# Window attention of a four-layer kernel: its instructions shared out anew between TensorE, VectorE, ScalarE and GpSimd

## The chip, the cores and the metric

The kernel runs on the 8 cores of one Trainium2 chip. Each core takes one of the four images in full through the attention stage and half of its channels in the stages after; no core waits for another. The metric is the device time in microseconds of the slowest core. Each core has a matrix engine (TensorE, PE in the profile), VectorE (DVE), ScalarE (ACT) and GpSimd (POOL), which work through their own queues of instructions in order and meet only by semaphores. Loads and stores go through SyncE's DMA queue (SP). SBUF is the on-chip memory; PSUM, in eight banks of 512 fp32 columns, takes TensorE's results. GpSimd's instructions here all have their operands in SBUF.

## The reference

Four residual layers on x of shape (4, 32, 64, 64), each on a normalization per channel. Only the first is touched by the change:

```python
x = roll(gn(x), (-4, -4))                     # shifted windows of 8 x 8
q, k, v = split(einsum('bchw,oc->bohw', x, qkv_w))   # 4 heads of 8
attn = einsum('wnqd,wnkd->wnqk', q, k) * 8 ** -0.5 + bias + mask
out = einsum('wnqk,wnkd->wnqd', softmax(attn), v)
x = x0 + roll(einsum('bchw,oc->bohw', out, proj_w) + proj_b, (4, 4))
```

Then follow a 3x3 convolution with quantized inputs and outputs, an up- and downsampling filter, and a deformable convolution; none of their code differs.

## The kernel before

The 128 partitions hold four quarters (row bands of 16) of an image by 32 channels, so that each core has 16 windows in a partition's quarter: two rows (r = 0, 1) of eight windows. `attention_layer` treats them as eight pairs of windows, j = 0 to 7; pairs 0 to 3 are row 0, pairs 4 to 7 row 1. `LAST` is 7. The order of each engine's work is written out by hand in its block; there is no scheduler.

Ahead of the pairs, the normalized rows R0 and R1 are projected to keys and queries. Keys are spread by head (`RK`: the keys of each head with the other heads' channels put to zero, by a multiplication with a mask column), queries scaled and copied (`LQ`). Row 0 goes in three portions (`FRONT`: windows 0 and 1, 2 and 3, 4 to 7), which serve pair 0, pair 1, and pairs 2 and 3. Row 1 is projected whole, its keys copied to `Ks1` and spread from there.

For each pair: TensorE makes the scores in `S0` or `S1`, two banks each, by turns (`scores`, L646). VectorE adds the bias table out of PSUM into `X` (L451, `add_bias`), takes the maximum of each group of 64 (L457), and the maximum is subtracted: by GpSimd in pairs 1 to 6 (L397), by VectorE itself in pairs 0 and 7 (L461), which are done in two pieces, one for each window (`pieces_of`). ScalarE takes exponentials (L564), TensorE transposes into `T0`, `T1` (L655), ScalarE copies them to `PT` (L574), TensorE multiplies with the values `Vm` and sums the exponentials (`values`, L673, L677) into bank `O`, for the last window `V`. VectorE takes the reciprocal of the sums (L479) and multiplies (L484, `divide`) into `On`. `divide` of pair j - 3 stands behind the maximum of pair j, so VectorE runs three pairs behind itself there. TensorE's loop has, for j: the scores of pair j + 2, the transposes of j, and the sums of j - 1.

The values come from `project_v` (L621), into bank O for row 0 and V for row 1, and are copied piecewise into `Vm`, by ScalarE for row 0 (L583), by VectorE for row 1 (L510). Output projections (`project_out`, L695) go into V for row 0, and into S0, S1 for row 1 in three pieces (windows 0 to 3, 4 to 6, 7); VectorE adds them to the residual x (`add_rows`, L489), takes statistics (L493), and places these for the next normalization (L149), with which the stage ends. GpSimd further builds three bias tables with masks (L389), normalizes row 1 (L384), and prepares the next stage (`prepare`, L197 to L204).

## Time and profile before

| | us |
|---|---|
| median of 3 runs (range) | 164.73 (164.48 to 165.1) |
| the profiled execution | 164.63 |
| its span, first to last instruction | 162.2 |
| busy in the span: TensorE, VectorE, ScalarE, GpSimd | 140.6, 121.0, 71.9, 27.7 |

The cores' spans are 162.2 or 162.1 us on six cores and 160.9 on cores 2 and 6, with mean granted TensorE clocks of 0.977 to 0.981 and 0.987 to 0.988. Core 0 is shown unless another is named.

```profile
## 2 busy tenths in 40 slices
PE   6989779689887988999998999999987999999530
...
DVE  6799985999997597582886364553678999969563
ACT  3157784545661046422493645333019663550001
POOL 1097463255700000410000000000000000035000
PEclk9999978999999999999999999999999999999995
DMA  4996000000000000000000000000000004250001
```

Each digit is the busy share of one fortieth of the span (4.05 us) in tenths. The attention stage takes the first thirteen or so. In a row of the timeline the first number is the start, the second the busy time from the first to the last of the merged instructions, then engine, line, operation, output and inputs, shapes and count; in brackets the idle time ahead of it and what ended it.

### The profile page before, as it was taken

How to read it: one execution, taken by the hardware profiler on the slowest of the kernel's cores; microseconds unless marked ns; L12 is line 12 of the kernel's file. 1: busy time of each engine (PE TensorE's matmuls, PEld its weight loads, DVE VectorE, ACT ScalarE, POOL GpSimd, SP SyncE). 2: the span in 40 equal slices, each digit the busy share in tenths (PEclk: the TensorE clock that was granted, in tenths of full speed). 3: DMA queues.
4: the chain of work that ended last, by engine and by line, in shares of the span. 5: the costliest groups of instructions: out<-in, count | busy, mean ns of one | idle time of the engine just before them, and what ended most of it. 6: DMA issues, size and time to landing. Idle time of an engine off the chain costs nothing. (4 is left out here: it accounts for less than half of the span.)

```text
span 162.2 us, 4299 instructions; the slowest of 8 cores (160.9 to 162.2 us)
## 1 busy us (share of the span) xinstructions
PE 140.6 (87%) x1808; PEld 91.3 (56%) x1808; DVE 121.0 (75%) x246; ACT 71.9 (44%) x151; POOL 27.7 (17%) x33
## 2 busy tenths in 40 slices
PE   6989779689887988999998999999987999999530
PEld 6965467476766874633675667667783332334420
DVE  6799985999997597582886364553678999969563
ACT  3157784545661046422493645333019663550001
POOL 1097463255700000410000000000000000035000
PEclk9999978999999999999999999999999999999995
DMA  4996000000000000000000000000000004250001
GB/s 118 211 273 176 0 0 6 0 4 0 4 6 0 4 0 0 4 4 0 0 0 4 2 0 4 0 4 0 0 0 16 25 3 54 41 35 0 0 0 65
DMA packets 3857, 4.31 MB, mean 27 GB/s; under 512 B 1152, under 2 KB 3008, under 8 KB 3840
## 3 DMA queue, kind: packets, MB, share of 16 engines
q1 hardware_dynamic: 3840, 4.05, 11.5%
q8 instruction: 14, 0.23, 0.5%
q14 instruction: 3, 0.02, 0.0%
HBM read 3.13 MB, written 0.26 MB: 21 GB/s over the span
## 5 line engine op out<-in xcount | busy, mean ns | idle before, releaser
L937 PE MATMUL pair<-xs,w1s 96*32 96x256 f32 (+1 forms) x216 | 15.9, 451 | 0.3 <-DVE xs L826 0.3
L1095 ACT ACTIVATE z<-pair,bias 128x138 f32<-128x138 f32 x32 | 9.4, 378 | 13.3 <-PE pair L1134 13.3
L1051 DVE COPY g<-pair 74x512 f32<-74x512 f32 x8 | 5.5, 687 | 11.9 <-PE pair L1154 11.9
L1258 POOL TENSOR_TENSOR sums<-sums,lifted 128x512 f32<-128x512 f32 x1 | 1.3, 1280 | 74.6 <-DVE lifted L1339 74.6
L397 POOL TENSOR_TENSOR X<-X,mx 128x1024 f32<-128x1024 f32 x6 | 11.4, 1903 | 14.4 <-DVE mx L457 14.4
L937 PEld LDWEIGHTS pair<-xs,w1s 96*32 96x32 f32 x216 | 6.9, 110 | 9.2 <-issue 5.4
L574 ACT ACTIVATE PT<-T 128x512 f32<-128x512 f32 x16 | 8.8, 594 | 7.4 <-PE T L655 7.4
L655 PE MATMUL T<-ident,X 128*128 128x128 f32 x64 | 9.0, 280 | 3.5 <-ACT X L564 3.5
L1153 PE MATMUL pair<-dm,z 128*74 128x64 f32 x128 | 11.3, 235 | 0.0
L191 PE MATMUL pair<-ident 128*128 128x128 f32 x86 | 11.2, 281 | 0.0
L564 ACT ACTIVATE X<-X 128x1024 f32<-128x1024 f32 (+1 forms) x10 | 8.9, 888 | 5.3 <-POOL X L397 3.7
L185 ACT ACTIVATE root<-mv,eps 128x1 f32<-128x1 f32 x4 | 1.2, 296 | 21.9 <-DVE mv L170 21.9
L1153 PEld LDWEIGHTS pair<-dm,z 128*74 128x74 f32 x128 | 9.8, 146 | 1.9 <-issue 1.7
L191 PEld LDWEIGHTS pair<-ident 128*128 128x128 f32 x86 | 10.1, 192 | 0.9 <-issue 0.8
L655 PEld LDWEIGHTS T<-ident,X 128*128 128x128 f32 x64 | 6.8, 141 | 6.3 <-ACT X L564 5.1
L457 DVE TENSOR_REDUCE mx<-X 128x16 f32<-128x1024 f32 (+1 forms) x10 | 10.1, 1006 | 0.3
L451 DVE TENSOR_TENSOR X<-S,table 128x1024 f32<-128x1024 f32 (+1 forms) x10 | 10.0, 1002 | 0.3 <-PE S L646 0.2
L673 PE MATMUL O<-PT,Vm 128*32 128x128 f32 x120 | 6.7, 298 | 2.9 <-DVE On L484 2.5
L646 PE MATMUL S<-RK,LQ 32*64 32x256 f32 x128 | 8.7, 387 | 0.6 <-DVE RK L439 0.6
L479 DVE RECIPROCAL inv<-O 128x128 f32<-128x128 f32 (+1 forms) x8 | 7.2, 900 | 2.6 <-PE O L677 2.6
L918 ACT ACTIVATE tg<-pair,magic 128x256 f32<-128x256 f32 (+1 forms) x9 | 4.9, 546 | 9.0 <-PE pair L937 8.9
L191 PE MATMUL T<-warm_in 128*128 128x128 f32 x38 | 6.5, 345 | 1.5 <-DVE warm_in L404 1.5
(205 smaller groups left out, 301.6 us busy)
## 6 DMA issues: line engine op xcount, KB each, us to landing
xw<-in_xw SPq DMA_DIRECT2D x2, 256.0 KB, 3.8
x<-in_x SPq DMA_DIRECT2D x1, 512.0 KB, 7.2
masks<-in_masks SPq DMA_DIRECT2D x1, 384.0 KB, 6.5
spread_y<-head_tanh SPq DMA_DIRECT2D x1, 256.0 KB
own_mask<-head_sig SPq DMA_DIRECT2D x8, 32.0 KB, 3.7
out<-y SPq DMA_DIRECT2D x2, 128.0 KB, 1.8
w3p<-in_w3p SPq DMA_DIRECT2D x1, 192.0 KB
w3m<-in_w3m SPq DMA_DIRECT2D x1, 192.0 KB
```

The lines of the kernel that those rows point to most:

```text
L191: nc.tensor.matmul(bank[:, 0:P], operand, operand, start=True, stop=True)
L397: nc.gpsimd.tensor_tensor(groups(X[j % DEEP]), groups(X[j % DEEP]), spread_out(mx[j % DEEP]), ALU.subtract).then_inc(s["d_pool"], 1)
L451: nc.vector.tensor_tensor(dst, src, bias, ALU.add).then_inc(s["added"], 1)
L457: nc.vector.tensor_reduce(per_group(mx[j % DEEP], w), groups(X[j % DEEP], w), AX_X, ALU.max).then_inc(s["mx_ready"], 1)
L479: nc.vector.reciprocal(inverse, total).then_inc(s["inv_ready"], 1)
L564: nc.scalar.activation(groups(X[j % DEEP], w), groups(X[j % DEEP], w), ACT.Exp).then_inc(s["e_ready"], 1)
L574: nc.scalar.activation(PT[j % 2][w][:, :, :], T[w][:, :, :], ACT.Copy).then_inc(s["t_copied"], 1)
L646: last = nc.tensor.matmul(S[j % 2][TOK * b:TOK * b + TOK, half, NH * TOK * w:NH * TOK * (w + 1)], LQ[r][part, first + w, :], RK[r][part, f ...
L655: last = nc.tensor.transpose(T[w][:, g, :], X[j % DEEP][:, g // 2, at:at + P], ident[:, :])
L937: last = nc.tensor.matmul(acc[half][g][C * b:C * b + C, columns], wts[:, 3 * g + row, :], xs[:, b, rows.start + row:rows.stop + row, :].re ...
L1095: nc.scalar.activation(dst, src, ACT.Prelu, bias=bias, alpha=SLOPE).then_inc(s["z_ready"], 1)
L1153: nc.tensor.matmul(sums[:, H * own:H * (own + 1)], z[c % 2][k][:, a, at], dm[:, :], start=own == 0, stop=False)
```

## The change

All edits are in `attention_layer`:

- Pair 0's two windows are scored into S0 and S1, each signalled by itself; pair j > 0 uses `S[(j + 1) % 2]`.
- Key spreads: VectorE keeps the first portion of row 0; the other two go from GpSimd and VectorE to ScalarE, straight from PSUM (`spread_front`). Of row 1's four heads ScalarE keeps one, GpSimd takes three.
- All differences are GpSimd's. Its third masked table comes after pair 3's difference.
- TensorE projects row 0's values behind the transposes of pair 0, and row 1's behind the sums of pair 1; ScalarE copies both, behind the exponentials of pairs 1 and 3.
- The sums of pair 6 go to S1's first bank, those of pair 7 to O and to S1's second bank; TensorE's order in the last pair is split by window.
- ScalarE copies the projection of row 0, and the first piece of row 1's, from PSUM to R0 and R1; GpSimd adds these to x, the first ahead of `prepare`, the other behind it. VectorE's first statistics stand ahead of pair 7's divisions.
- The scaling of row 1's queries moves behind pair 2's maximum; `inv` has two buffers; the last output piece goes to V.

```diff
-        OUT_BANKS = [[V[:, :]] * 2, [S[0][:, 0, :], S[0][:, 1, :], S[1][:, 0, :]]]
+        OUT_BANKS = [[V[:, :]] * 2, [S[0][:, 0, :], S[0][:, 1, :], V[:, :]]]
+        OUT_COPIES = {(0, 0): R[0][:, :, :].rearrange("p w q -> p (w q)"), (1, 0): R[1][:, :, :].rearrange("p w q -> p (w q)")}
...
+        def sums_bank(j, w):
+
+            return S[1][:, 0, :] if j == LAST - 1 else S[1][:, 1, :] if (j, w) == (LAST, 1) else O[:, :]
+
...
+        def scores_of(j, w):
+
+            return by_window(S[w] if j == 0 else S[(j + 1) % 2], w)
+
+        def scored_through(j, w):
+
+            return 1 + w if j == 0 else j + 2
...
+            for j in range(LAST):
+                for w in pieces_of(j):
+                    subtract(j, w)
+                if j < 3:
+                    spread_keys(j)
+                if j == 3:
+                    shifted_table(NVARIANT - 2)
+            for w in range(2):
+                subtract(LAST, w)
...
+            def add_rows(r, i, copied):
+                pool.wait_ge(s["out_copied"], copied)
+                for half in range(r + 1):
+                    for dst, src in residual_pieces(r, half, i):
+                        nc.gpsimd.tensor_tensor(dst, src, dst, ALU.add).then_inc(s["x_pool"], 1)
+
+            pool.wait_ge(x_loaded, 16)
+            add_rows(0, 0, 1)
             prepare(nc, pool, keep)
+            add_rows(1, 0, 2)
...
+                after(dve, s["normed"], count - 2)
...
-            def statistics(i, first, rows, added):
-                dve.wait_ge(s["x_added"], added)
+            def statistics(i, first, rows, by_pool, by_dve):
+                dve.wait_ge(s["x_pool"], by_pool)
+                after(dve, s["x_added"], by_dve)
...
-                if j == 3:
-                    dve.wait_ge(s["v_done"], 2)
-                    dve.wait_ge(s["v_zero"], 2)
-                    for odd, i in VALUE_PIECES:
-                        nc.vector.tensor_copy(*value_piece(1, odd, i)).then_inc(s["v_dve"], 1)
             for w in range(2):
                 add_bias(LAST, w)
                 maximum(LAST, w)
-                subtract(LAST, w)
                 divide(LAST - 3 + w, None, LAST - 2 + w)
-            dve.wait_ge(x_loaded, 16)
-            dve.wait_ge(s["proj_done"], 2)
-            add_rows(0, 0)
-            statistics(0, SHIFT, WS, NADD)
             divide(LAST - 1, None, LAST)
-            dve.wait_ge(s["proj_done"], 3)
-            add_rows(1, 0)
+            statistics(0, SHIFT, WS, 3, 0)
             for w in range(2):
                 divide(LAST, w, LAST + 1 + w)
+            dve.wait_ge(x_loaded, 16)
             for i in range(1, 3):
                 dve.wait_ge(s["proj_done"], 3 + i)
                 add_rows(1, i)
-            statistics(1, RQ - SHIFT, SHIFT, NADD + 2 + 2 + 2)
-            statistics(2, 0, SHIFT, NADD + 2 + 2 + 4)
+            statistics(1, RQ - SHIFT, SHIFT, 4, 2 + 2)
+            statistics(2, 0, SHIFT, 5, 2 + 4)
...
+            def spread_front(i):
+                act.wait_ge(s["k_done"], i + 1)
+                act.wait_ge(s["masks_set"], 2)
+                for h in range(NH):
+                    dst, keys, only = keys_for(bank_windows(KEY_BANKS[i], FRONT[i]), 0, FRONT[i], h)
+                    nc.scalar.activation(dst, keys, ACT.Identity, scale=only).then_inc(s["k_act"], 1)
...
+            def copy_values(r):
+                act.wait_ge(s["v_zero"], r + 1)
+                act.wait_ge(s["v_done"], r + 1)
+                for odd, i in VALUE_PIECES:
+                    nc.scalar.activation(*value_piece(r, odd, i), ACT.Copy).then_inc(s["v_act"], 1)
+
...
+            exps(0, 0)
+            copy_keys()
+            exps(0, 1)
+            for w in range(2):
+                copy_t(0, w)
+            spread_keys(3)
+            for j in range(1, LAST):
+                exps(j, None)
+                if j == 1:
+                    copy_values(0)
+                if j == 3:
+                    copy_values(1)
...
+            exps(LAST, 0)
+            copy_t(LAST, 0)
+            act.wait_ge(s["proj_done"], 2)
+            nc.scalar.activation(OUT_COPIES[0, 0], V[:, :], ACT.Copy).then_inc(s["out_copied"], 1)
+            exps(LAST, 1)
+            copy_t(LAST, 1)
+            act.wait_ge(s["proj_done"], 3)
+            nc.scalar.activation(*(a.rearrange("p (h c) -> p h c", h=2)[:, :, 0:SHIFT * WS * 4] for a in (OUT_COPIES[1, 0], OUT_BANKS[1][0])), ACT.Copy)\
...
+                    pe.wait_ge(s["k_act"], 2 * NH)
                     pe.wait_ge(s["q_copied"], 3)
                 if j == NW // 2:
-                    pe.wait_ge(s["k_act"], NH)
+                    pe.wait_ge(s["k_act"], 2 * NH + 1)
+                    pe.wait_ge(s["k_pool"], NH - 1)
                     pe.wait_ge(s["q_row"], 1)
+                if j == 1:
+                    pe.wait_ge(s["added"], pieces_through(0, 0))
...
-                last.then_inc(s["s_done"], 1)
+                    if j == 0 or w == 1:
+                        last.then_inc(s["s_done"], 1)
...
+                if j < LAST - 1:
+                    after(pe, s["normed"], j)
+                elif (j, w) == (LAST, 0):
+                    pe.wait_ge(s["normed"], LAST - 1)
+                else:
+                    pe.wait_ge(s["added"], pieces_through(LAST - 1, None))
...
-            pe.wait_ge(s["v_loaded"], 16)
-            pe.wait_ge(s["k_spread"], 2 * NH)
-            project_v(0)
             scores(1)
             pe.wait_ge(s["r_pool"], 1)
             project(1, range(NW), wk, V, s["k_done"])
 
-            for j in range(NPAIR):
+            for j in range(LAST):
                 if j + 2 < NPAIR:
                     scores(j + 2)
...
-                    pe.wait_ge(s["k_copied"], 2)
+                    pe.wait_ge(s["v_loaded"], 16)
+                    project_v(0)
+                    pe.wait_ge(s["k_copied"], 1)
                     project(1, range(NW), wq, V, s["q_done"])
-                if j == 1:
-                    pe.wait_ge(s["q_row"], 1)
-                    project_v(1)
...
+                if j == 2:
+                    pe.wait_ge(s["q_row"], 1)
+                    project_v(1)
+            transposes(LAST, 0)
+            for w in range(2):
+                values(LAST - 1, w)
+            values(LAST, 0)
+            transposes(LAST, 1)
             project_out(1, 0, LAST - 1)
-            for w in range(2):
-                values(LAST, w)
+            values(LAST, 1)
```

Where the order of the queues moves, at three places. VectorE, from the first key spread to pair 1 (`X0` to `X2` are the score buffers, `mx` the maxima), before:

```order
L439 TENSOR_SCALAR RK0<-O,consts 128x2x64 [waits k_done]
L439 TENSOR_SCALAR RK0<-O,consts 128x2x64 x3
L451 TENSOR_TENSOR X0<-S0,table 128x2x256 [waits s_done,bias_loaded]
L457 TENSOR_REDUCE mx0<-X0 128x2x4 [waits added]
L461 TENSOR_TENSOR X0<-X0,mx0 128x2x256 [waits mx_ready]
L451 TENSOR_TENSOR X0<-S0,table 128x2x256 [waits s_done,bias_loaded]
L457 TENSOR_REDUCE mx0<-X0 128x2x4 [waits added]
L461 TENSOR_TENSOR X0<-X0,mx0 128x2x256 [waits mx_ready]
L451 TENSOR_TENSOR X1<-S1,table 128x1024 [waits s_done]
L457 TENSOR_REDUCE mx1<-X1 128x16 [waits added]
L503 TENSOR_SCALAR LQ1<-V 128x512 [waits q_done]
```

and now:

```order
L462 TENSOR_SCALAR RK0<-T0,consts 128x2x64 [waits k_done]
L462 TENSOR_SCALAR RK0<-T0,consts 128x2x64 x3
L472 TENSOR_TENSOR X0<-S0,table 128x2x256 [waits s_done,bias_loaded]
L476 TENSOR_REDUCE mx0<-X0 128x2x4 [waits added]
L472 TENSOR_TENSOR X0<-S1,table 128x2x256 [waits s_done,bias_loaded]
L476 TENSOR_REDUCE mx0<-X0 128x2x4 [waits added]
L472 TENSOR_TENSOR X1<-S0,table 128x1024 [waits s_done]
L476 TENSOR_REDUCE mx1<-X1 128x16 [waits added]
L472 TENSOR_TENSOR X2<-S1,table 128x1024 [waits s_done]
L476 TENSOR_REDUCE mx2<-X2 128x16 [waits added]
L517 TENSOR_SCALAR LQ1<-V 128x512 [waits q_done]
```

The second spread and both differences of pair 0 are gone from between, the pairs' adds follow each other, and row 1's queries (LQ1) stand one pair later.

VectorE again, pair 7 and behind it (`inv` the reciprocals, `On` the normalized output, `x` the residual), before:

```order
L451 TENSOR_TENSOR X1<-S1,table 128x2x256 [waits t_done,s_done]
L457 TENSOR_REDUCE mx1<-X1 128x2x4 [waits added]
L461 TENSOR_TENSOR X1<-X1,mx1 128x2x256 [waits mx_ready]
L479 RECIPROCAL inv<-O 128x128 [waits pv_done]
L484 TENSOR_TENSOR On<-O,inv 128x256 [waits proj_done,inv_ready]
L451 TENSOR_TENSOR X1<-S1,table 128x2x256 [waits t_done,s_done]
L457 TENSOR_REDUCE mx1<-X1 128x2x4 [waits added]
L461 TENSOR_TENSOR X1<-X1,mx1 128x2x256 [waits mx_ready]
L479 RECIPROCAL inv<-O 128x128 [waits pv_done]
L484 TENSOR_TENSOR On<-O,inv 128x256 [waits proj_done,inv_ready]
L489 TENSOR_TENSOR x<-V,x 128x7x8x8 [waits proj_done,x_loaded]
L489 TENSOR_TENSOR x<-V,x 128x8x4 x2
```

and now:

```order
L472 TENSOR_TENSOR X1<-S0,table 128x2x256 [waits t_done,s_done,table_ready]
L476 TENSOR_REDUCE mx1<-X1 128x2x4 [waits added]
L494 RECIPROCAL inv1<-O 128x128 [waits normed,pv_done]
L499 TENSOR_TENSOR On<-O,inv1 128x256 [waits proj_done,inv_ready]
L472 TENSOR_TENSOR X1<-S0,table 128x2x256 [waits t_done,s_done,table_ready]
L476 TENSOR_REDUCE mx1<-X1 128x2x4 [waits added]
L494 RECIPROCAL inv0<-O 128x128 [waits normed,pv_done]
L499 TENSOR_TENSOR On<-O,inv0 128x256 [waits proj_done,inv_ready]
L494 RECIPROCAL inv1<-S1 128x128 [waits normed,pv_done]
L499 TENSOR_TENSOR On<-S1,inv1 128x256 [waits proj_done,inv_ready]
L509 BN_STATS stats1<-x 128x6 [waits x_pool]
```

The differences and the first three adds to x are gone, the sums of pair 6 are read from S1, and the first statistics wait for GpSimd (`x_pool`).

GpSimd, from the first table to pair 5's and pair 3's difference (`RK1` row 1's spread keys), before:

```order
L389 TENSOR_TENSOR table<-masks,table 128x256 [waits masks_loaded,bias_loaded]
L389 TENSOR_TENSOR table<-masks,table 128x256 x2
L374 TENSOR_TENSOR RK0<-Ks0,consts 128x4x64 [waits k_copied,masks_set]
L374 TENSOR_TENSOR RK0<-Ks0,consts 128x4x64 x3
L397 TENSOR_TENSOR X1<-X1,mx1 128x1024 [waits mx_ready,table_ready]
L397 TENSOR_TENSOR X2<-X2,mx2 128x1024 [waits mx_ready]
L397 TENSOR_TENSOR X0<-X0,mx0 128x1024 [waits mx_ready]
L397 TENSOR_TENSOR X1<-X1,mx1 128x1024 [waits mx_ready]
L397 TENSOR_TENSOR X2<-X2,mx2 128x1024 [waits mx_ready]
L397 TENSOR_TENSOR X0<-X0,mx0 128x1024 [waits mx_ready]
```

and now:

```order
L389 TENSOR_TENSOR table<-masks,table 128x256 [waits masks_loaded,bias_loaded]
L389 TENSOR_TENSOR table<-masks,table 128x256
L393 TENSOR_TENSOR X0<-X0,mx0 128x2x256 [waits mx_ready,masks_set]
L393 TENSOR_TENSOR X0<-X0,mx0 128x2x256 [waits mx_ready]
L385 TENSOR_TENSOR RK1<-Ks1,consts 128x8x64 [waits k_copied]
L393 TENSOR_TENSOR X1<-X1,mx1 128x1024 [waits mx_ready]
L385 TENSOR_TENSOR RK1<-Ks1,consts 128x8x64 [waits k_copied]
L393 TENSOR_TENSOR X2<-X2,mx2 128x1024 [waits mx_ready]
L385 TENSOR_TENSOR RK1<-Ks1,consts 128x8x64 [waits k_copied]
L393 TENSOR_TENSOR X0<-X0,mx0 128x1024 [waits mx_ready]
L389 TENSOR_TENSOR table<-masks,table 128x256
```

Pair 0's differences come in, the spreads are now row 1's and stand between the differences of pairs 0 to 3, and the third table is later.

## Rows read from the trace of the kernel before

**Rows 1.** Waits, 8 to 56 us, core 0: engine, line, waited for, total us, times, longest.

```profile
POOL X L397 <- DVE mx L457: 14.4, 6, 6.0
...
DVE inv L479 <- PE O L677: 2.6, 2, 2.3
...
DVE x L489 <- PE S L695: 0.9, 2, 0.4
...
DVE X L451 <- PE S L646: 0.3, 1, 0.3
```

**Rows 2.** Timeline (start us, busy us) of VectorE; its group of differences, busy, mean ns.

```profile
9.95 1.11 DVE L439 TENSOR_SCALAR RK<-O,consts 128x128 f32<-128x128 f32 x4
...
L461 DVE TENSOR_TENSOR X<-X,mx 128x512 f32<-128x512 f32 x4 | 3.0, 740 | 0.1
```

**Rows 3.** Timeline of VectorE, pairs 3 to 5.

```profile
25.95 0.96 DVE L479 RECIPROCAL inv<-O 128x128 f32<-128x128 f32 x1 [2.27 <-PE O L677]
...
27.28 1.77 DVE L510 COPY Vm<-V 64x256 f32<-64x256 f32 x4
...
29.08 1.23 DVE L451 TENSOR_TENSOR X<-S,table 128x1024 f32<-128x1024 f32 x1
...
32.80 1.21 DVE L451 TENSOR_TENSOR X<-S,table 128x1024 f32<-128x1024 f32 x1
```

**Rows 4.** Timeline of VectorE, last pair and end of the stage.

```profile
45.02 0.69 DVE L461 TENSOR_TENSOR X<-X,mx 128x512 f32<-128x512 f32 x1
...
45.63 0.95 DVE L479 RECIPROCAL inv<-O 128x128 f32<-128x128 f32 x1
...
46.95 0.81 DVE L489 TENSOR_TENSOR x<-V,x 128x448 f32<-128x448 f32 x3
...
49.73 0.48 DVE L489 TENSOR_TENSOR x<-S,x 128x128 f32<-128x128 f32 x2
...
52.69 0.42 DVE L489 TENSOR_TENSOR x<-S,x 128x96 f32<-128x96 f32 x2 [0.43 <-PE S L695]
...
54.65 0.23 DVE L149 TENSOR_TENSOR placed<-stats,consts 128x72 f32<-128x72 f32 x1
```

**Rows 5.** Timeline of ScalarE.

```profile
13.23 1.58 ACT L583 ACTIVATE Vm<-O 64x256 f32<-64x256 f32 x4 [0.57 <-PE O L621]
...
17.88 1.33 ACT L557 ACTIVATE RK<-Ks,consts 128x512 f32<-128x512 f32 x2
```

**Rows 6.** GpSimd: line L374, groups of all stages by form, two timeline rows.

```profile
L374 POOL TENSOR_TENSOR RK<-Ks,consts x4: 607/610/1060, 12.4 to 14.5; 128x256 f32<-128x256 f32 x4
...
L397 POOL TENSOR_TENSOR X<-X,mx 128x1024 f32<-128x1024 f32 x6 | 11.4, 1902 | 14.4 <-DVE mx L457 14.4
...
L384 POOL TENSOR_SCALAR R<-xw,mv,rstd 128x512 f32<-128x512 f32 x1 | 2.2, 2242 | 6.7 <-DVE rstd L172 6.7
...
L1258 POOL TENSOR_TENSOR sums<-sums,lifted 128x512 f32<-128x512 f32 x1 | 1.3, 1281 | 74.6 <-DVE lifted L1339 74.6
...
40.89 1.18 POOL L197 MEMSET pad<- 128x1296 f32 x1
...
43.11 0.40 POOL L204 TENSOR_SCALAR gains<-vecs 128x1 f32<-128x1 f32 x2
```

**Rows 7.** Timeline of TensorE.

```profile
10.09 1.09 PE L646 MATMUL S<-RK,LQ 32*64 32x256 f32 x16 [0.55 <-DVE RK L439]
...
21.27 1.81 PE L655 MATMUL T<-ident,X 128*128 128x128 f32 x8 [2.07 <-ACT X L564]
...
44.67 0.41 PE L677 MATMUL O<-PT,same_head 128*32 128x64 f32 x16
```

**Rows 8.** Windows 20 to 25 us of cores 0 and 2 (clock: PEclk); VectorE's timeline, core 2.

```profile
core 0: us, PE busy (x) PEld busy (x) DVE busy (x) ACT busy (x) POOL busy (x), PEclk, DMA share, GB/s
20.00:25.00 5.00, 3.73 (x24) 3.50 (x28) 3.60 (x4) 3.54 (x6) 3.28 (x3) 0.66 0.00 0
...
20.00:25.00 5.00, 3.29 (x72) 2.95 (x75) 4.26 (x5) 3.70 (x6) 3.28 (x3) 1.00 0.00 0
...
53.44 0.23 DVE L149 TENSOR_TENSOR placed<-stats,consts 128x72 f32<-128x72 f32 x1
```

More of the change, by code:

```diff
@@ L243, in attention_layer @@
         PT = [[mem.sb(f"PT{i}{w}", [P, 4, P]) for w in range(2)] for i in range(2)]
-        inv = mem.sb("inv", [P, 2, TOK])
+        inv = [mem.sb(f"inv{i}", [P, 2, TOK]) for i in range(2)]
         On = mem.sb("On", [P, NW, 2, TOK])
@@ L268, in attention_layer @@
         LAST = NPAIR - 1
-        SHARED = range(0)
-        NADD = 3
         def residual_pieces(r, half, i):
-            windows, bank = OUT[r][i], OUT_BANKS[r][i]
+            windows, bank = OUT[r][i], OUT_COPIES.get((r, i), OUT_BANKS[r][i])
             if r == 0:
@@ L370, in _, with spread_keys, shifted_table, subtract @@
                 .then_inc(s["id_ready"], 1)
-            def spread(windows, h):
-                dst, keys, only = keys_for(Ks[0][:, windows.start:windows.stop, :], 0, windows, h)
-                nc.gpsimd.tensor_tensor(dst, keys, only.rearrange("p (o i) -> p o i", o=1).broadcast_to([P, len(windows), TOK]), ALU.mult)\
-                    .then_inc(s["spread"], 1)
-            def add_shared(j):
-                pool.wait_ge(s["s_copied"], j - SHARED.start + 1)
-                half = by_window(X[j % DEEP], None)[:, 1]
-                nc.gpsimd.tensor_tensor(half, half, bias_of(j, None)[:, 1], ALU.add).then_inc(s["added_pool"], 1)
+            def spread_keys(h):
+                dst, keys, only = keys_for(Ks[1][:, :, :], 1, range(NW), h)
+                pool.wait_ge(s["k_copied"], 1)
+                nc.gpsimd.tensor_tensor(dst, keys, only.rearrange("p (o i) -> p o i", o=1).broadcast_to([P, NW, TOK]), ALU.mult)\
+                    .then_inc(s["k_pool"], 1)
+            def shifted_table(i):
+                nc.gpsimd.tensor_tensor(table[:, i + 1, :], masks[:, i, :], table[:, 0, :], ALU.add).then_inc(s["table_ready"], 1)
+            def subtract(j, w):
+                pool.wait_ge(s["mx_ready"], pieces_through(j, w))
+                nc.gpsimd.tensor_tensor(groups(X[j % DEEP], w), groups(X[j % DEEP], w), spread_out(mx[j % DEEP], w), ALU.subtract)\
+                    .then_inc(s["d_pool"], 1)
             pool.wait_ge(xw_part[1], 16)
@@ L713, in _ @@
             project(1, range(NW), wk, V, s["k_done"])
-            for j in range(NPAIR):
+            for j in range(LAST):
                 if j + 2 < NPAIR:
                     scores(j + 2)
-                if j == 0:
-                    pe.wait_ge(s["k_copied"], 1)
-                    pe.wait_ge(s["q_copied"], len(FRONT))
                 for w in range(2):
```

112 lines of the change are left out of this document (31 added, 81 removed).

## The prediction, made before the changed kernel was run

> **What bounds the kernel now.** I read the slices of the page first: TensorE and VectorE are busy nearly throughout, and DMA is over after the first tenths, until the last quarter. Only the attention stage is touched. It ends at 54.65 us, when VectorE writes the placed statistics [rows 4]; what follows is the same code in the same order, so a change in that time moves the end of the span one for one.
>
> The waits come second [rows 1]. GpSimd waits 14.4 us, six times, for VectorE's maxima, so it does not limit. VectorE waits for TensorE 2.6 us ahead of reciprocals, 0.9 in all ahead of residual adds, of which one of 0.4 lies in the stretch counted below, and 0.3 ahead of a bias add: 3.3 us. In the other 39 of the 42.7 us from 9.95 to 52.69 it works. So the stage is VectorE's queue. The timelines show it: the second key spread at 9.95 [rows 2], the one long idle of 2.27 us before 25.95, then value copies for 1.77 us, then a period of 3.7 us (29.08 to 32.80) made of add, maximum, reciprocal and product without a gap [rows 3], and the last pair, where difference, divisions and residual adds follow one another [rows 4].
>
> TensorE's clock has a part in this. On core 0, from 20 to 25 us, the granted clock is 0.66: of its levels 2.4 and 1.2 GHz it spends much of the stretch at the lower, having idled 2.07 us ahead of the transposes at 21.27 [rows 7]. On core 2 the same stretch stands at 1.00, and there the placed statistics come at 53.44 and not 54.65 [rows 4, 8]. The low clock costs 1.2 us, to the end.
>
> **What leaves VectorE's queue.** By busy time: the second spread, four in 1.11; four differences, 3.0 [rows 2]; the copies of values, 1.77 [rows 3]; the residual adds out of V, 0.81, and of the first piece out of S, 0.48 [rows 4]. That is 7.2. A successor starts 0.08 before the busy time ends (45.02 and 0.69 make 45.71, the next starts at 45.63), for four differences 0.3, and as much at one more place: 6.8 us. Nothing is added to this queue but waits.
>
> **What waits replace it.** I walk the new order with the durations of before. VectorE has the first spread done at 10.03, 1.03 ahead of the second's end. TensorE's scores of pair 0 start at 10.09 and take 1.09 for two windows [rows 7]; now the first window is signalled by itself, at 10.7, and its add starts at 10.8: 0.8 idle, where the second spread stood. Adds and maxima of pair 0 then run without their differences and pair 1 is added at 13.5, since TensorE has no value projection ahead of its scores any more.
>
> ScalarE now does the other two spreads, straight from PSUM. Nearest rows: its 512-wide spreads, two in 1.33, and the copies of 256 columns, four in 1.58 [rows 5]. I take 0.40 us each for 256 and by the line 0.28 for 128: pair 1's four end at 11.1, those of pairs 2 and 3 at 13.5, the queries at 13.8; TensorE, behind scores(1) and the key projection, is there at 14.2. The ends: 0.2 each if the start is hidden wholly, which gains nothing as TensorE is later, and 0.67 each, the whole price of 512, which makes scores(2) 0.7 late, and VectorE, which comes to them at 15.9, does not see it before 15.9 either. So nothing, either way.
>
> Now GpSimd. It does the 512-wide differences of pair 0, three spreads of 512 between the pairs' differences, and the third table later. What is a 512? By the plain rows 1.28; on the line between the spread of 256 (0.61) and the difference of 1024 (1.90), 1.04 [rows 6]. With 1.04 (with 1.28 in brackets) its queue runs: pair 0's second difference ends at 14.7 (14.9), the first spread at 16.2 (16.4), pair 1's difference at 18.05 (18.3), the second spread at 19.1 (19.6), pair 2's difference at 20.9 (21.4), the third spread at 22.0 (22.7). Scores(4) wait for this one. Meanwhile ScalarE, after pair 1's exponentials, copies values for 1.58 us, up to 20.7 (20.95); TensorE's sums of pair 0 follow in 0.95, and VectorE, through with pair 3's maximum at 21.94, divides at once (0.1 later). The 2.27 us of idle are gone. What is left: 0.1 before the query copy, 0.4 before pair 3's add, whose scores now stand behind value and query projections; none (0.6) before pair 4's add, whose scores run 1.1 us after 22.0 (22.7); 0.2 before pair 5's, behind the second value projection. Pair 4 is added at 23.3 (24.0), against 29.08.
>
> To pair 7 the period of 3.7 us holds: VectorE has the same four instructions a pair. At the last pair, VectorE came at 45.63 to the sums of pair 5 that TensorE ended at 45.08, 0.55 late [rows 4, 7]. Without two differences of 0.61 it comes 0.7 early, and with the signal idles 0.9. The sums of pairs 6 and 7 have banks of their own and are there in time.
>
> ScalarE copies the projection out of V once pair 7's first transposes are copied, in 0.6; GpSimd adds 448 and twice 32 columns. At 2.5 ns a column (1.28 for 512) that is 1.1 and, with a start of 0.2, twice 0.25: 1.6. VectorE's first statistics, now ahead of the last divisions, wait 0.7 us for it. Then 0.3 before the add behind the last projections. Idle after: 0.8, 0.1, 0.4, 0, 0.2, 0.9, 0.7 and 0.3 make 3.4 (with the 0.6 and 0.1 of the slower rate 4.1).
>
> **The sum.** Removed 6.8; idle 3.3 before and 3.4 (4.1) after: the stage ends 6.7 (6.0) us sooner. GpSimd must not end it: after the first residual adds it prepares the next stage, 40.89 to 43.51, 2.6 us [rows 6], which lay under VectorE's tail before, then adds twice 128 columns, 0.9. That is ready 3.5 us after the first adds, and VectorE's last statistics come 3.9 after them: a slack of 0.4, no more. I take a 512 near the middle, as its operands are one full and one repeated like those of the 1.90 row, but the spread once took 1.06 for 256: 6.4. The profiled execution took 164.63, 162.2 of it span and 2.4 around it, which is 0.1 below the median of 164.73. So 164.63 - 6.4 = 158.2.
>
> GpSimd is slowed beside a VectorE instruction with two SBUF operands: of the spreads of 256 one takes 1.06 against 0.61, in the stretch where the differences of pair 0 lie, and the four differences have a mean of 0.74 against 0.69 at 45.02 [rows 2, 4, 6]. The change takes all of these from VectorE; its other adds here read one operand from PSUM. The Trainium skill, GPSIMD Engine Reference, "Specifications", has the same: GpSimd shares SBUF interfaces with VectorE and contends with instructions of two SBUF inputs. That page's "Engine selection" speaks against the change: two-input elementwise work belongs on VectorE, GpSimd being about twice as slow. The trace agrees on the price (0.69 and 1.28 for 512). Were the price the time, four differences would cost 2.4 us more and the result be some 160.6; the waits say that GpSimd had 14.4 us to spare, and where that does not do, rivals B and C price it.
>
> **Rivals.**
> A. The low clock stays on some core. TensorE still idles 0.4 and 0.8 us between 19 and 23 us, and the time is that of the slowest of eight cores. Against: the longest gap falls from 2.07 to 0.8. Price 1.2 [rows 4, 8]: 159.4.
> B. GpSimd ends the stage. If its residual adds, whose rows are runs of eight elements, go at the rate of its 2.24 us row for 512 [rows 6], 768 columns cost 3.4 and their starts 0.5 against 2.5. The first statistics and the end both hang on this: 1 to 1.4 more, 159.4.
> C. Slower than before: all the 512-wide instructions that GpSimd gets run at 2.24 and over. Its five in the front push the last spread to 27.3, scores(4) 5.0 behind my middle, and with B's 1.4 the gain is gone at about 2.2 us each: 164.6. Each tenth of a microsecond more costs 0.5, so 166 at 2.5. For it: that one row, and a spread at 1.06. Against: the plain 512-wide row at 1.28 and six at 1.90 for twice the size.
> D. The front does not do what it says: its gain ends at scores(4), because value copies on ScalarE, ahead of pair 1's transposes, and the third spread come late together. Then 2 us of idle before pair 4 stay: 160.2.
>
> **How the numbers follow.** Forecast 0.57, A 0.19, B 0.14, C 0.05 (0.03 slower by over 0.5%, 0.02 no change), D 0.05. The forecast's own range is 157.2 to 159. For eight in ten I take 157.2 to 160.3: the low end is the fast rate with 0.7 us less idle, the high end holds A, B and D but not A with B. Half a per cent, 0.8 us, is what a measurement can tell here from no change. Faster 0.95, same 0.02, slower 0.03.
>
> **What would show it.** Pair 4's add at 23 to 24 us, the placed statistics at 47.9 to 48.7, no idle of 2 us on VectorE, one of 0.9 for pair 5's sums. GpSimd's 512-wide rows at 1.0 to 1.3, the last spread done by 22.7. VectorE waits for GpSimd 0.7 us once, and not at the end. Granted clock 1.00 on every core from 20 to 25. I am wrong if VectorE idles over 1 us ahead of pair 4, if GpSimd's five residual adds exceed 3 us, or if the stages behind differ in length by more than 0.5 us.

## The result and the profile after

The changed kernel takes 157.97 us (median of 4, 157.8 to 158.01), the kernel before in the same rounds 164.91 (164.48 to 165.59): a ratio of 0.957, 95% interval 0.954 to 0.961, where 158.2 was forecast. A second series gave 157.92 and 0.958 (0.956 to 0.960). The profiled execution took 157.98, its span 156.3 and what lies around it 1.7. Two executions of the experiments below, at 167.18 and 177.24 us, were disturbed and count in the ranges and medians but not in the ratios.

The page of after, its slowest core (4): span, busy times, and the row of the granted clock.

```profile
span 156.3 us, 4310 instructions; the slowest of 8 cores (155.5 to 156.3 us)
...
PE 139.9 (90%) x1808; PEld 91.1 (58%) x1808; DVE 114.6 (73%) x229; ACT 73.8 (47%) x161; POOL 34.4 (22%) x41
...
PEclk9999999999999999999999999999999999999997
```

VectorE lost 6.4 us of busy time, GpSimd gained 6.7, and the dent in the granted clock in the sixth and seventh slice is gone. VectorE's timeline on core 0, the core shown before:

```profile
10.88 0.69 DVE L472 TENSOR_TENSOR X<-S,table 128x512 f32<-128x512 f32 x1 [0.85 <-PE S L659]
...
19.26 1.23 DVE L472 TENSOR_TENSOR X<-S,table 128x1024 f32<-128x1024 f32 x1 [0.28 <-issue]
...
21.76 0.96 DVE L494 RECIPROCAL inv<-O 128x128 f32<-128x128 f32 x1
...
23.15 1.23 DVE L472 TENSOR_TENSOR X<-S,table 128x1024 f32<-128x1024 f32 x1
...
27.31 1.23 DVE L472 TENSOR_TENSOR X<-S,table 128x1024 f32<-128x1024 f32 x1 [0.36 <-PE S L659]
...
36.30 0.96 DVE L494 RECIPROCAL inv<-O 128x128 f32<-128x128 f32 x1 [0.16 <-PE O L693]
...
39.94 0.96 DVE L494 RECIPROCAL inv<-O 128x128 f32<-128x128 f32 x1 [0.91 <-PE O L693]
...
41.55 0.96 DVE L494 RECIPROCAL inv<-S 128x128 f32<-128x128 f32 x1 [0.19 <-PE S L693]
...
43.31 0.69 DVE L509 BATCH_NORM_STATS2 stats<-x 128x6 f32<-128x512 f32 x1 [0.34 <-POOL x L419]
...
46.08 0.42 DVE L504 TENSOR_TENSOR x<-S,x 128x96 f32<-128x96 f32 x2 [0.50 <-PE S L711]
...
46.85 0.42 DVE L504 TENSOR_TENSOR x<-V,x 128x16 f32<-128x16 f32 x4 [0.35 <-PE V L711]
...
48.00 0.23 DVE L149 TENSOR_TENSOR placed<-stats,consts 128x72 f32<-128x72 f32 x1
```

The reciprocal that had waited 2.27 us [rows 3] follows its maximum at once, pair 4 is added at 23.15 instead of 29.08, and the placed statistics come at 48.00 instead of 54.65 [rows 4]. Between the first spread, at 8.91, and the placed statistics lie 39.1 us of which VectorE works 34.4, where it was 45.7 and 40.9. GpSimd on core 0:

```profile
12.44 1.04 POOL L393 TENSOR_TENSOR X<-X,mx 128x512 f32<-128x512 f32 x1 [0.74 <-DVE mx L476]
...
20.80 1.04 POOL L385 TENSOR_TENSOR RK<-Ks,consts 128x512 f32<-128x512 f32 x1
...
41.73 1.55 POOL L419 TENSOR_TENSOR x<-R,x 128x448 f32<-128x448 f32 x3 [1.57 <-ACT R L607]
...
45.78 0.86 POOL L419 TENSOR_TENSOR x<-R,x 128x128 f32<-128x128 f32 x2
```

Every 512-wide row takes 1.04, the third spread ends at 21.84. From the waits of core 0, 8 to 50 us:

```profile
POOL X L393 <- DVE mx L476: 8.9, 7, 2.3
```

GpSimd's slack for the differences falls from 14.4 [rows 1] to 8.9 us; the granted clock from 20 to 25 us is 1.00 on all eight cores (0.66 on core 0 before [rows 8]).

From here on "the stage" is the time from the first bias add to the placed statistics of one core. It was 43.0 to 43.3 us before on six cores and 41.7 on cores 2 and 6, those at the full clock; after it is 37.1 on all eight. What follows it takes 107.5 to 107.8 us in both, so within the span the gain is the stage's. Of its 6.2 us, 1.6 is what the low clock had cost: on core 2 of before the reciprocal that waits 2.27 us on core 0 waits only 0.67.

```profile
24.74 0.96 DVE L479 RECIPROCAL inv<-O 128x128 f32<-128x128 f32 x1 [0.67 <-PE O L677]
```

The slowest core is slow before the stage begins. TensorE, cores 0 and 4 of after, from 4.66 us up to the first norm's gather (L165), and the gather on core 2 of before; in front of it stand the dummy matmuls of `keep_warm` (L191), which multiply operands that nobody needs:

```profile
4.66 1.64 PE L191 MATMUL T<-warm_in 128*128 128x128 f32 x12
6.54 0.39 PE L165 MATMUL O<-placed,consts 128*128 128x48 f32 x2 [0.24 <-DVE placed L149]
...
4.66 2.77 PE L191 MATMUL T<-warm_in 128*128 128x128 f32 x12
7.22 0.50 PE L165 MATMUL O<-placed,consts 128*128 128x48 f32 x2
...
7.00 0.32 PE L165 MATMUL O<-placed,consts 128*128 128x48 f32 x2
```

On core 4 the same dummies take 1.1 us longer, the gather starts 0.7 later, and the first add stands at 11.67, not 10.88. That puts the placed statistics of core 4 at 48.77: the slowest span shrinks by 5.9 us where core 0's stage end comes 6.65 sooner. Late cores are not new. Cores 2 and 6 of before add first at 11.70 and 11.64, not 11.32; as they are the two that kept the full clock, they still ended first, and the lateness did not show in the time.

The profiled execution fell by 6.65 all the same, as 0.75 less lay around its span. That is no chance of one execution: around the slowest span lie 2.3 to 2.5 us in every execution of the kernel before and 1.7 to 1.8 in every one of after. No run shows why.

### The profile page after: what moved, and what is told of

It is laid out like the page before. It is cut to its first block and busy times, and to the rows that moved or that the text cites. A ratio compares the mean times of both kernels' runs of the same rounds, so it can differ in the third digit from the quotient of the medians.

```text
span 156.3 us, 4310 instructions; the slowest of 8 cores (155.5 to 156.3 us)
## 1 busy us (share of the span) xinstructions
PE 139.9 (90%) x1808; PEld 91.1 (58%) x1808; DVE 114.6 (73%) x229; ACT 73.8 (47%) x161; POOL 34.4 (22%) x41
## 5 line engine op out<-in xcount | busy, mean ns | idle before, releaser
L393 POOL TENSOR_TENSOR X<-X,mx 128x1024 f32<-128x1024 f32 (+1 forms) x10 | 15.6, 1559 | 8.9 <-DVE mx L476 8.9
L191 PE MATMUL pair<-ident 128*128 128x128 f32 x86 | 11.2, 281 | 0.0
L191 PEld LDWEIGHTS pair<-ident 128*128 128x128 f32 x86 | 10.1, 192 | 0.9 <-issue 0.8
L191 PE MATMUL T<-warm_in 128*128 128x128 f32 x38 | 7.6, 384 | 1.5 <-DVE warm_in L428 1.5
L191 PEld LDWEIGHTS T<-warm_in 128*128 128x128 f32 x38 | 7.2, 292 | 1.5 <-DVE warm_in L428 1.5
L1485 PE MATMUL b<-xydiff,w 128*32 128x512 f32 x64 | 7.3, 594 | 0.0
```

Source lines behind the costliest of these rows:

```text
L191: nc.tensor.matmul(bank[:, 0:P], operand, operand, start=True, stop=True)
L393: nc.gpsimd.tensor_tensor(groups(X[j % DEEP], w), groups(X[j % DEEP], w), spread_out(mx[j % DEEP], w), ALU.subtract)\
L1485: last = nc.tensor.matmul(bank[C * b:C * b + C, columns], wt[:, k, :], patch(source[group], PIXELS, b, PACKS[k].row, PACKS[k].col, range(f ...
```

## The experiments

| kernel | median (range), us | ratio to before, 95% | stage, us |
|---|---|---|---|
| after, second series | 157.92 (157.66 to 158.0) | 0.958 (0.956 to 0.960) | 37.1 |
| pairs 0 and 7 differenced on VectorE | 160.0 (159.34 to 160.31) | 0.970 (0.966 to 0.974) | 38.6 |
| row 1's values copied on VectorE | 158.89 (158.83 to 159.21) | 0.964 (0.962 to 0.967) | 38.2 |
| GpSimd given one more 512 | 159.09 (158.85 to 159.18) | 0.965 (0.963 to 0.967) | 38.1 |
| kernel before, TensorE kept busy | 164.62 (163.8 to 167.18) | 0.998 (0.995 to 1.000) | 41.7 to 43.2 |
| first residual adds on VectorE | 160.06 (159.86 to 160.12) | 0.971 (0.968 to 0.974) | 37.6 |
| the same again | 160.05 (159.66 to 177.24) | 0.970 (0.966 to 0.973) | 37.6 |
| the same, no dummies behind | 160.36 (160.17 to 160.48) | 0.972 (0.969 to 0.976) | 37.6 |
| after, 8 dummies ahead, not 13 | 159.46 (158.61 to 160.08) | 0.968 (0.965 to 0.970) | 37.1 |
| statistics behind a division | 157.63 (157.54 to 157.79) | 0.957 (0.955 to 0.958) | 36.7 |
| three edits of the tail | 156.91 (156.04 to 156.98) | 0.950 (0.948 to 0.953) | 35.9 |
| the three, 8 dummies ahead | 158.11 (157.43 to 158.29) | 0.959 (0.956 to 0.961) | 35.9 |

Each series had runs of the kernel before beside it, with medians of 164.6 to 164.9. Around the slowest span lie 1.7 to 1.8 us in these kernels too, but 2.0 to 2.1 in the one with the differences on VectorE, 1.9 to 2.1 in the three with the residual adds there, and 2.3 to 2.5 in the kernel before with TensorE kept busy. The second series of after:

> The changed kernel once more, unedited, as the yardstick for the three beside it: 158.0 us, 0.957 of the time before.

### Is VectorE's queue the stage?

Two parts are undone, each alone. First the differences of pairs 0 and 7 (L461 of before):

```diff
+            def subtract_here(j, w):
+                dve.wait_ge(s["mx_ready"], pieces_through(j, w))
+                nc.vector.tensor_tensor(groups(X[j % DEEP], w), groups(X[j % DEEP], w), spread_out(mx[j % DEEP], w), ALU.subtract)\
+                    .then_inc(s["d_dve"], 1)
...
                     maximum(j, w)
+                    if j == 0:
+                        subtract_here(j, w)
...
                 maximum(LAST, w)
+                subtract_here(LAST, w)
```

> The changed kernel, but the four differences of pairs 0 and 7 are VectorE's again. Theory Q (VectorE's queue sets the stage, and a part moved off it brings its time less the waits that it lays bare): in the front pair 1's maximum comes 1.4 us later and with it GpSimd's chain of difference and spreads, so that the third spread ends and scores(4) start 1.3 us later; at the end the two differences of 0.61 fall into the waits of 0.16 and 0.91 us ahead of the divisions of pairs 4 and 5 and cost 0.2. In all +1.5, 159.5 us. Rival R (the gain came from the clock and the reordering, VectorE's share was hidden anyway): 158.0, no change. Rival S (every microsecond counts): +2.6, 160.6.

The stage grows by 1.47 us. VectorE, core 0:

```profile
12.71 0.69 DVE L477 TENSOR_TENSOR X<-X,mx 128x512 f32<-128x512 f32 x1
13.32 0.68 DVE L469 TENSOR_TENSOR X<-S,table 128x512 f32<-128x512 f32 x1
...
29.15 1.23 DVE L469 TENSOR_TENSOR X<-S,table 128x1024 f32<-128x1024 f32 x1 [0.36 <-PE S L667]
...
45.16 0.69 DVE L511 BATCH_NORM_STATS2 stats<-x 128x6 f32<-128x512 f32 x1 [0.24 <-POOL x L416]
```

From one maximum to the next add it is 1.33 us with a difference between (11.99 to 13.32), 0.60 without (11.61 to 12.21 in after): four cost 2.9. The 0.91 of idle ahead of pair 5's division is gone and the waits fall by 1.2 in all; three waits fewer also mean three more successors that start 0.08 before the busy time ahead of them is over. That leaves 1.5. All of it comes from pair 0: pair 5's add, counted from this core's first add at 11.26, is 1.46 later than in after, and of pair 7's two differences nothing is left at the end, where 0.2 was expected. So a VectorE instruction taken away is paid out less the wait that follows, the way the prediction counted, and the two of pair 7 paid nothing. The median rose 2.0 and lies between the 1.5 of this theory and the 2.6 of the one by which every microsecond counts; the stage decides for the first. Of the 0.6 beyond the stage 0.3 lies around the span, and the rest was not traced.

Then the value copies of row 1:

```diff
-                if j == 3:
-                    copy_values(1)
...
                 if j >= 3:
                     divide(j - 3, None, j - 2)
+                if j == 4:
+                    for odd, i in VALUE_PIECES:
+                        nc.vector.tensor_copy(*value_piece(1, odd, i)).then_inc(s["v_dve"], 1)
```

> The changed kernel, but row 1's values are copied by VectorE, behind the division of pair 1 (the projection stays behind the sums of pair 1). Q: 1.77 us of copies, of which the wait of 0.36 us ahead of pair 5's add hides a part: +1.4, 159.4 us. R: no change, 158.0. If ScalarE's queue was a bound too (it copies them ahead of pair 3's transposes), something is given back: +1.0 or less.

Stage +1.09, time +0.9 to 1.0: direction right, 0.3 to 0.5 less than expected. VectorE and ScalarE, core 0:

```profile
26.97 1.77 DVE L524 COPY Vm<-V 64x256 f32<-64x256 f32 x4
28.77 1.23 DVE L472 TENSOR_TENSOR X<-S,table 128x1024 f32<-128x1024 f32 x1
...
27.91 1.09 ACT L588 ACTIVATE PT<-T 128x512 f32<-128x512 f32 x2 [2.12 <-PE T L672]
```

The copies also fill the 0.36 us that VectorE would wait ahead of pair 5's add, which stands 1.36 later than in after, both counted from the first add. The rest went into the later waits ahead of the divisions in pair 7, of 0.16 and 0.91 (now none and 0.86), which I had not credited. The time is also what the third guess had, by which ScalarE's queue was a bound too and gives something back. The rows speak against that: without the copies ScalarE only waits 2.12 us for TensorE and copies pair 3's transposes at 27.91, 27.87 in after.

### How much room has GpSimd?

One 512-wide multiplication into a buffer that is no longer read, behind the second spread:

```diff
                 if j < 3:
                     spread_keys(j)
+                if j == 1:
+                    nc.gpsimd.tensor_tensor(Ks[0][:, :, :], Ks[1][:, :, :], head_mask[:, 1:2].rearrange("p (o i) -> p o i", o=1).broadcast_to([P, NW, TOK]), ALU.mult)
```

> The changed kernel with one 512-wide multiplication more on GpSimd (the second spread once more, into a buffer that nobody reads), 1.04 us, between the second spread and pair 2's difference. If GpSimd's queue ends together with VectorE's there (the third spread ends at 22.6, scores(4) start at 22.7), the add of pair 4 comes 0.9 us later and the stage with it: 158.9 us. If it has slack, as the waits of 8.9 us suggest: 158.0.

It takes 1.04 us, at 18.93. VectorE ahead of pair 4's add, core 0:

```profile
24.14 1.23 DVE L474 TENSOR_TENSOR X<-S,table 128x1024 f32<-128x1024 f32 x1 [0.97 <-PE S L661]
```

The whole 1.0 us arrives at the stage's end. In the profile of after this queue waits 8.9 us for maxima, but none of it lies between 15.0 and 24.4 us, and pair 4's scores, which need the third spread, are there just as VectorE comes for them. Two engines are level there; by these rows a faster VectorE alone would gain nothing in the front, which no run tried.

### The clock in the kernel before

Eight dummy matmuls fill TensorE's gap of 2.07 us [rows 7] in the kernel before:

```diff
+                if j == 1:
+                    pe.wait_ge(s["v_act"], len(VALUE_PIECES))
+                    keep_warm(nc, O[:, :], warm_in[:, 0:P], 8)
                 for w in range(2):
                     transposes(j, w)
```

> The kernel before, with eight more matmuls of 128 x 128 zeros into bank O ahead of pair 1's transposes, about 2 us, where TensorE idled 2.07 us. Their result is overwritten. If the low clock there costs what the undisturbed cores show, it stays at 1.00 on all cores from 20 to 25 us and the stage ends 1.2 us sooner: 163.5 us. Rival: the idle time was not what made the clock fall, or VectorE's wait has another cause: 164.7.

A miss: no gain. TensorE, core 1, and then the windows 30 to 36 us of cores 0 and 1:

```profile
19.16 2.05 PE L191 MATMUL O<-warm_in 128*128 128x128 f32 x16
...
31.37 0.43 PE L673 MATMUL O<-PT,Vm 128*32 128x128 f32 x8 [1.84 <-DVE On L484]
```

```profile
core 0: us, PE busy (x) PEld busy (x) DVE busy (x) ACT busy (x) POOL busy (x), PEclk, DMA share, GB/s
30.00:36.00 6.00, 4.17 (x79) 3.00 (x77) 5.90 (x8) 3.13 (x5) 3.37 (x2) 1.00 0.01 3
...
30.00:36.00 6.00, 4.63 (x73) 3.56 (x74) 5.90 (x7) 1.87 (x3) 3.80 (x2) 0.72 0.01 3
```

The low level is gone from 20 to 26 us on all cores and, as expected, four of them have the stage of 41.7. On the other four it comes back behind the next long gap, 1.84 us ahead of a `values` that waits for a division, and costs 1.1 to 1.5; the first four have the same gap and keep their level. One of eight cores is enough to keep the time. In after the longest gap of TensorE between 11 and 36 us is 0.4, and the level stays high on all cores. That the missing gaps are the reason is argued, not shown by a run of its own.

### The residual adds, and dummies at the wrong place

VectorE again takes the first two pieces straight from PSUM, at its places of before:

```diff
-            add_rows(0, 0, 1)
             prepare(nc, pool, keep)
-            add_rows(1, 0, 2)
...
+            add_rows(0, 0)
+            statistics(0, SHIFT, WS, 3, 0)
             divide(LAST - 1, None, LAST)
-            statistics(0, SHIFT, WS, 3, 0)
+            dve.wait_ge(s["proj_done"], 3)
+            add_rows(1, 0)
```

> The changed kernel, but VectorE adds the projection of row 0 and the first piece of row 1's to x straight from PSUM, in the places of before; the two copies on ScalarE are gone. Q: 0.85 and 0.48 us return to VectorE's tail, the wait of 0.34 for GpSimd goes, and the 0.19 ahead of pair 6's division is filled: +0.7, 158.7 us. Rival G (GpSimd's adds at the end of the stage, with a slack of half a microsecond, cost as much as they save): 158.0 or faster. S: +1.3, 159.3.

The stage grew by 0.5, near the 0.7 expected, but the time by 2.1. TensorE and VectorE, core 0:

```profile
45.96 0.69 PE L706 MATMUL S<-On,wp 128*128 128x96 f32 x4 [1.25 <-DVE On L496]
...
47.76 3.09 PE L191 MATMUL T<-ident 128*128 128x128 f32 x14
51.15 0.56 PE L165 MATMUL pair<-placed,consts 128*128 128x72 f32 x2 [0.30 <-PEq L222]
```

```profile
51.74 0.48 DVE L170 BATCH_NORM_AGGREGATE mv<-pair 128x2 f32<-128x72 f32 x1 [2.43 <-PE pair L165]
```

In after the same two rows of TensorE are:

```profile
44.84 0.69 PE L711 MATMUL S<-On,wp 128*128 128x96 f32 x4 [0.56 <-DVE On L499]
...
46.65 1.81 PE L191 MATMUL T<-ident 128*128 128x128 f32 x14
```

TensorE idles 1.25 us ahead of the second piece's projection, on all eight cores, where it was 0.56. On six of them the clock then falls, and the seven dummies behind the last projection take 3.09 us instead of 1.81; the gather of the next norm stands in the queue behind them, so the statistics placed at 49.08 are used at 51.74, 2.7 us later instead of 1.2. Was it chance, and are the dummies to blame? The same kernel again, and one without them:

> The kernel of the experiment in which VectorE keeps the first residual adds (L489 of before), unchanged. It stood at 160.06 us, 2.1 above the changed kernel, although its stage was only 0.5 longer. If the rest (1.4 us behind the placed statistics on six cores) comes from the way this kernel leaves TensorE, it shows again: 160.1 and 2.5 to 2.75 us from the placed statistics to mv. If it was chance of that one run: 158.5.

> The same kernel without the seven dummy matmuls that TensorE has queued behind the last output projection. Theory: these are what the gather matmul of the next norm stands behind, at the low clock in 3.1 us where they take 1.8 at the high one; without them the gather starts when its operand is there, whatever the clock: placed statistics to mv at most 1.25 us on every core, the stage 37.6, and the time 158.5. Rival 1: it is the low clock as such that makes the gather and what follows slow; then mv stays late, and the time stays at 160. Rival 2: without the dummies TensorE goes into the next stage at the low clock, and that costs there what is saved here: mv in time, but the rest of the span over 108.3 us and the time at 159.3 or more.

```diff
-            keep_warm(nc, flat[0], ident[:, :], 7)
```

The first repeats: 160.05, with 2.5 to 2.75 us up to mv on the cores with a late gather, three this time, and 1.24 on the others. In the second the gather is in time on every core (mv at most 1.27 us behind), and yet the time is 160.36. TensorE, core 6:

```profile
49.68 0.67 PE L165 MATMUL pair<-placed,consts 128*128 128x72 f32 x2 [1.71 <-PEq L222]
50.15 6.57 PE L191 MATMUL pair<-ident 128*128 128x128 f32 x36
```

The dummies of the next stage take 6.57 us at the low clock (4.23 in after) and now hold up its first transposes; what follows the stage lasts 108.1 to 109.3 us on the eight cores, not 107.5. That is the second rival: my theory of who stands in whose way was right, and the low clock sent the bill to the next queue. The kernel before has the gap of 0.56 too, so this is no gain of the change over it: the change avoids a loss that the adds would bring at these places. No run varied the gap alone.

### Fewer dummies at the start

Core 4's late start suggested that 8 leading dummies do as well as 13:

```diff
-            keep_warm(nc, flat[0], warm_in[:, 0:P], 13)
+            keep_warm(nc, flat[0], warm_in[:, 0:P], 8)
```

> The changed kernel with 8 in place of 13 dummy matmuls (keep_warm, L191) ahead of the first norm's gather matmul (L165); nothing else. In the changed kernel the dummies end, by core, at 6.3 to 7.4 us while the placed statistics are there at 6.39, and mv comes at 6.97 to 7.76; on seven of eight cores the stage's first bias add is at 10.88 or 11.26, on core 4 at 11.67. Theory: what makes a core late at the start is the queue of dummies in front of the gather while the granted clock is still low; 13 take up to 3.83 us, 8 would take 2.4 and end at 6.0 even then. So mv at 6.97 and the first add at 10.88 to 10.95 on every core, spans of 155.5, and the time 0.4 to 0.8 lower: 157.4. Rival: the dummies are needed there, the clock rises later without them, the projections and scores behind run at the low level, and the time is 158.5 or more.

> The kernel with the three edits of the tail (statistics behind the first division of pair 7, project_out(0, 1) ahead of the transposes of pair 6, ScalarE's copy of it earlier), which stood at 156.91 us, with 8 in place of 13 leading dummies. Theory: both gains add, as they lie at either end of the stage: stage 35.9 as before, first add at 10.88 on all cores, 156.3. Rival, as for the other kernel: the clock rises later, 157.4 or more.

The rival won in both: they take 1.5 and 1.2 us more than the same kernels with 13. TensorE, core 4 of the first:

```profile
6.54 0.63 PE L165 MATMUL O<-placed,consts 128*128 128x48 f32 x2 [1.25 <-DVE placed L149]
6.97 2.89 PE L191 MATMUL T<-warm_in 128*128 128x128 f32 x12
9.66 0.98 PE L628 MATMUL T<-R,wqk 128*128 128x128 f32 x4
```

The gather starts at 6.54 on this core too, but the six dummies behind it take 2.89 us (1.57 on core 0) and the first projection comes at 9.66, not 8.40; this core's first add is at 12.31. The late start of after, 0.8 us on core 4, is the smaller of two evils. The traced execution, at 158.64, is one of the two fastest of six; what adds up to 1.4 us more in the others was not traced.

### The tail

First the statistics only, moved behind the first division of pair 7, so that GpSimd's adds are long there:

```diff
-            statistics(0, SHIFT, WS, 3, 0)
-            for w in range(2):
-                divide(LAST, w, LAST + 1 + w)
+            divide(LAST, 0, LAST + 1)
+            statistics(0, SHIFT, WS, 3, 0)
+            divide(LAST, 1, LAST + 2)
```

> The changed kernel, but VectorE's first statistics stand behind the division of pair 7's first window and not ahead of both. Theory Q: that division no longer waits for GpSimd's residual adds (0.34 us) nor for the statistics (0.61), so the second output projection, which TensorE starts 0.56 us after it is free, starts half a microsecond sooner and the stage ends 0.5 us sooner: 157.5 us. Rival: TensorE's queue is the bound there (two projections and the last sums before it), gain 0.1 or none: 157.9.

The stage is 0.44 shorter, as expected; the median gains 0.3. Then, on top, the second half of row 0's projection ahead of pair 6's transposes on TensorE, and on ScalarE pair 7's first exponentials and that projection's copy ahead of pair 6's copies:

```diff
+                if j == LAST - 1:
+                    project_out(0, 1, 4)
                 for w in range(2):
                     transposes(j, w)
...
+                if j == LAST - 1:
+                    exps(LAST, 0)
+                    act.wait_ge(s["proj_done"], 2)
+                    nc.scalar.activation(OUT_COPIES[0, 0], V[:, :], ACT.Copy).then_inc(s["out_copied"], 1)
                 for w in range(2):
                     copy_t(j, w)
```

> stat_behind, and in addition TensorE does the second projection of row 0 ahead of pair 6's transposes (where it idles 0.66 us) and not behind them, and ScalarE takes the exponentials of pair 7's first window and the copy out of V ahead of the copies of pair 6's transposes, so that those of the second window no longer wait behind the copy out of V. Theory Q: the wait of 0.9 us for the sums of pair 5 falls to 0.2, sums of pairs 6 and 7 come 0.6 to 0.9 sooner, GpSimd's residual adds with them; the stage ends 1.6 us sooner, 156.4 us. Rival: only stat_behind's part is seen, as the chain over pair 7's second window (maximum, difference, exponentials, transposes, copy, sums) is the bound: 157.4.

156.91, 1.0 us below after, between the 1.6 hoped for and the 0.6 of the rival; the stage is 1.23 shorter. The two later edits were not run apart. VectorE, core 0:

```profile
39.59 0.96 DVE L494 RECIPROCAL inv<-O 128x128 f32<-128x128 f32 x1 [0.22 <-PE O L694]
...
45.96 0.42 DVE L504 TENSOR_TENSOR x<-V,x 128x16 f32<-128x16 f32 x4 [0.60 <-PE V L712]
```

The wait of 0.91 is down to 0.22, that for GpSimd is gone. The last add waits 0.60 instead of 0.35, for TensorE, which shows no idle time in its timeline from 38 us to its last projection: by these rows it bounds the end now. This is the best of the kernels run.

## Why the prediction held, and where its steps were off

**What leaves VectorE's queue** (6.8 us). The placed statistics of core 0 come 6.65 sooner. Counted alike, with both waits ahead of the last adds, VectorE's waits were 3.75 us before and are 3.94 now, 0.2 more where 0.1 was forecast; so some 6.8 was removed, as forecast. Undoing the four differences and the copies gave 1.5 and 1.1 back, so both are shown to be part of it. That the residual adds are too rests on their 0.5. The move of the key spreads and the new places and banks of TensorE's work were not undone: for them the account rests on the rows.

**What waits replace it.** The 0.85 ahead of the first add, 0.28 (0.4) ahead of pair 3's, none ahead of pair 4's, 0.36 (0.2) ahead of pair 5's and 0.91 (0.9) ahead of its division were foreseen. Not so 0.16 and 0.19 ahead of the divisions of pairs 4 and 6, for which the prediction had the sums there in time, nor 0.50 where it had 0.3 ahead of the last projections' add; the 0.1 ahead of the query copy did not come. The first statistics wait for GpSimd 0.34, not 0.7. GpSimd was not faster, as its adds take 1.55 (1.6); by these rows it is the two small waits, 0.35 together, that made VectorE later. The misses cancel.

**GpSimd.** I took a 512 near the middle of 1.04 and 1.28 and held back 0.3 us for it. It is 1.04 every time, the low end, on the line between 256 and 1024 [rows 6]; the walk without brackets holds within 0.2 us, pair 4's add standing at 23.15 for 23.3. Its late adds end at 46.64, 0.6 ahead of the statistics that need them (0.4 forecast), so rival B fell, and with 1.04 a piece rival C too. That nothing is left ahead of pair 4's add, as the faster walk had it, hides how near it was: one more 1.04 cost 1.0.

**Contention.** The difference of pair 0 took 0.77 and 0.81 us on VectorE in the kernel before, beside GpSimd's spreads, and takes 0.69 in the experiment, where GpSimd is idle at 12.71. In after no VectorE instruction of two SBUF operands stands beside GpSimd's in the front, and the spread at 1.06 has no successor. This agrees with the Trainium skill (GPSIMD Engine Reference, "Specifications"), by which the two engines share SBUF interfaces and contend where VectorE reads two operands there. The same page's "Engine selection" would leave such work on VectorE, GpSimd being about twice as slow with two inputs. The price here is less, 1.04 for 0.69 or 1.5 times, and the time went the other way: the four differences on GpSimd save 1.5 us, as their price was paid in its idle time.

**ScalarE.** The spreads straight from PSUM take 1.14 for four of 128 columns and 1.57 for four of 256 (0.28 and 0.40 each were taken), and never hold up TensorE.

**The clock and the start.** Rival A did not come: 1.00 from 20 to 25 us on every core. But its price was read too low. The 1.2 us compare the placed statistics of cores 0 and 2, and core 2 had begun 0.4 late; from stage to stage the low clock cost 1.6, which is also what the reciprocal's wait shows, 2.27 on core 0 and 0.67 on core 2. Much of the idle time that the prediction saw vanish from VectorE's queue was thus TensorE's low clock. The start is the step that was missing: the prediction took core 0's stage for the kernel's time, and a core that begins 0.8 late sets it. Rival D fell with pair 4's add.

**Luck.** The mechanism held: the stage of core 0 ends 6.65 sooner where 6.4 was taken. That the time agrees so well is luck in part. The late core took back 0.75 us of the 6.65, and 0.75 less lies around the span, where the prediction left 2.4 us untouched. Neither was foreseen, the second is unexplained, and they cancel.

## What to carry to other kernels

Walk the queue of the engine that never idles: what is taken from it counts in full, less the waits that open behind it, and work is moved to an engine not by its price but by its free time in the same microseconds. Test the receiving engine with one extra instruction: a queue that waits 9 us in a stage can still be level with the critical path for 9 others. Dummy matmuls stand in the queue ahead of real ones: at the low clock they were nearly twice as long here (2.89 us for 1.57, 3.09 for 1.81) and held up a gather that could have run, and taking them away moved the loss to what came next. Compare all cores, not the slowest alone: a core that starts late can hide behind one that is slowed for another reason.

## What was unexpected of the hardware

- The low level of TensorE's clock moved when its gap was filled: in the kernel before from 20 to 25 us to 30 to 36 us, on four of eight cores with the same program and the same gap of 1.83 or 1.84 us ahead of it (0.72 on core 1, 1.00 on core 0).
- Equal dummies took 1.57 or 2.9 us on different cores near 7 us, while the window from 6 to 9 us of core 4 shows a granted clock of 1.00 in after and in the kernel with 8 leading dummies. Near the start the column does not tell of it; the durations do.
- With a gap of 1.25 us in place of 0.56 on TensorE, what follows the stage took up to 1.5 us longer, in two series: on six of eight traced cores in one, on three in the other.
- What lies between the slowest span and the device time is a property of the kernel, not a constant: 2.3 to 2.5 us before, 1.7 to 1.8 after, in every execution. What sets it is open.
